# A two-layer decoder with two expert stages on one core: GpSimd's drained steps in halves, routing work at other places

### Which function is being tuned?

```python
# x: (16, 128, 128) float32, 16 batches of 128 tokens; 16 heads of 8
x = layernorm(x + causal_attention(x, L0 weights))
x = layernorm(x + cosine(x Wv + bv, ctx_768 Wt + bt))                # dots / max(|v||t|, 1e-8), 128 x 128 for a batch
# L0 ffn, 8 experts, 2 picks, the second pick sees the first one's output
gate_weights = softmax(x @ gate_W + gate_b)
topk_vals, topk_idx = top_k(gate_weights, 2)
boost = x
for i in range(2):
    eo = expert[topk_idx[i]](boost)                # relu(x W1 + b1) W2 + b2
    outs.append(eo)
    boost = boost + 0.5 * eo
fused = sum(topk_vals[i] * outs[i])
x = layernorm(x + (layernorm(x + fused) * gamma + beta))
x = layernorm(x + causal_attention(x, L1 weights))                   # S = 128, so the window is whole
x = layernorm(x + cross_attention(x, ctx_768))
# L1 ffn, 16 experts, 3 picks, gates renormalised over the picks
x = layernorm(x + sum_k gate_k * expert_k(x))
```

### What does the change do?

`attention_pool` yields twice in a step, and `beside_backs` takes one half step before each of the first 14 scatters (three halves before the first). In layer 0 the first routing's slots begin at (14, 3), and the picks' pieces are taken from (14, 0). In the second attention the first routing of layer 1 runs up to its slots at the same place as before, and its owners and gates at (X1, 0), where the drain begins. In the last expert stage the second routing runs its picks at tile 8 and its slots at tile 9, with the prefix on TensorE at tile 9 in place of 11. The first group of the layer 0 combination is fetched and summed before the second group is fetched, and its statistics and both normalisations are placed at earlier tiles of r1B. The statistics of group 1 move from (14, 3) to (15, 0), and its spread on GpSimd from (14, 2) to (15, 1).

```diff
--- before.py
+++ after.py
@@ -811,6 +811,7 @@
                                                       padded(1 - par, side, 0), ALU.subtract)
                     ins.then_inc(p.v_parts, 1)
                 beside(i, 1)
+                yield i, 0
                 if p is first:
                     cosine_rstd_pool(pool, gates0, i)
                 if live(p, i - 2):
@@ -819,7 +820,7 @@
                                             ALU.pow).then_inc(p.rstd, 1)
 
                 beside(i, 2)
-                yield i
+                yield i, 1
 
             for i in p.steps(1):
                 yield from step(i, i % 2)
@@ -1609,7 +1610,7 @@
         X0, X1 = B, 3 * B
         logged0 = [(gates0.read, r.lo + r.nb) for r in routes0]
         logged1 = [(gates1.kept, gates1.done(2 * B + r.lo + r.nb + 3)) for r in routes1]
-        stats_at = {(14, 3): (1, 0), (16, 2): (1, 1), (18, 1): (2, 0), (20, 1): (2, 1), (20, 3): (3, 0),
+        stats_at = {(15, 0): (1, 0), (16, 2): (1, 1), (18, 1): (2, 0), (20, 1): (2, 1), (20, 3): (3, 0),
                     (22, 1): (3, 1), (23, 1): (4, 0), (25, 1): (4, 1)}
         inner_at = {(15, 2): 1, (19, 1): 2, (21, 1): 3, (24, 0): 4}
         outer_at = {(17, 2): 1, (21, 2): 2, (23, 2): 3, (26, 2): 4}
@@ -1670,7 +1671,7 @@
                     some(attention, 2)
                 if t == 1:
                     pe.wait_ge(gates1.kept, gates1.done(X1))
-                if t == 11:
+                if t == 9:
                     pe.wait_ge(later.y, X1)
                     prefix_pe(pe, routes1[1], bank[7])
 
@@ -1703,8 +1704,10 @@
                 if t == r1A.starts_at:
                     soft_act(act, routes0[1])
                     peaks_act(act, routes0[1])
-                if t == r1B.starts_at + 9:
+                if t == r1B.starts_at + 6:
                     inner0_act(act, fusing, groups[0])
+                if t == r1B.starts_at + 14:
+                    outer0_act(act, fusing, groups[0])
 
             def beside1(i, g):
                 if (i, g) in inner_at:
@@ -1721,13 +1724,12 @@
                     some(attention, 2)
                 if t == 9:
                     soft_act(act, routes1[1])
-                if t == 11:
+                if t == 10:
                     peaks_act(act, routes1[1])
 
             attention = attention_act(act, first, beside0)
             until(attention, (X0, 1))
             tiles_act(act, moe0, beside_tiles0)
-            outer0_act(act, fusing, groups[0])
             attention = attention_act(act, later, beside1)
             until(attention, (X1, 1))
             tiles_act(act, moe1, beside_tiles1)
@@ -1767,10 +1769,11 @@
                     dve.wait_ge(s_late, LATE)
                     nc.vector.tensor_copy(earlier[:], earlier_f)
                     chain["picks"] = picks_dve(dve, routes0[0], rank0, logged0[0])
-                if i == 14 and g in (1, 2):
+                if i == 14 and g in (0, 1):
                     go("picks", 6)
-                if (i, g) == (15, 0):
+                if (i, g) == (14, 3):
                     chain["slots"] = route0_dve(dve, routes0[0], bank[6])
+                    go("slots", 5)
                 if i == 15:
                     go("slots", 5)
 
@@ -1782,9 +1785,9 @@
                     go("picks", 20)
                     chain["slots"] = route0_dve(dve, routes0[1], bank[7])
                     go("slots", 20)
-                if t == r1B.starts_at + 5:
+                if t == r1B.starts_at + 3:
                     stats0_dve(dve, fusing, groups[0], 0)
-                if t == r1B.starts_at + 12:
+                if t == r1B.starts_at + 10:
                     stats0_dve(dve, fusing, groups[0], 1)
 
             def beside1(i, g):
@@ -1797,20 +1800,23 @@
                     go("picks", 6)
                 if (i, g) == (LOGGED + 1, 0):
                     chain["slots"] = route1_dve(dve, routes1[0], bank[4 + (LOGGED + 1) % 2])
-                if i == LOGGED + 1:
-                    go("slots", 5)
+                if i == LOGGED + 1 and g < 2:
+                    go("slots", (5, 4)[g])
+                if (i, g) == (X1, 0):
+                    go("slots", 20)
 
             def beside_tiles1(t):
                 if t < 8:
                     some(attention, 2)
                 if t == 8:
                     chain["picks"] = picks_dve(dve, routes1[1], rank1, logged1[1])
-                if 8 <= t < 11:
-                    go("picks", 6)
-                if t == 11:
+                if t == 8:
+                    go("picks", 20)
+                if t == 9:
                     chain["slots"] = route1_dve(dve, routes1[1], bank[7])
-                if 11 <= t < 15:
-                    go("slots", 5)
+                    go("slots", 9)
+                if 10 <= t < 14:
+                    go("slots", 3)
 
             attention = attention_dve(dve, first, beside0)
             until(attention, (X0, 1))
@@ -1850,7 +1856,7 @@
             def beside_backs(t):
                 if t == 0:
                     some(attention, 2)
-                if t % 2 == 1 and t <= 11:
+                if t <= 13:
                     some(attention, 1)
 
             sends_1 = [(k, b) for k in range(TOP) for b in range(routes1[0].nb)]
@@ -1863,10 +1869,10 @@
             assert begun == len(sends_1)
 
             def beside1(i, late):
-                if (i, late) == (14, 2):
-                    spread0_pool(pool, fusing, groups[1], 0)
                 if (i, late) == (15, 0):
                     fetch0_pool(pool, groups[2], r1B)
+                if (i, late) == (15, 1):
+                    spread0_pool(pool, fusing, groups[1], 0)
                 if (i, late) == (15, 2):
                     full0_pool(pool, fusing, groups[1])
                 if (i, late) == (16, 0):
@@ -1891,16 +1897,15 @@
                     send_pool(pool, routes1[0], send_at[i, late])
 
             attention = attention_pool(pool, first, beside0)
-            until(attention, X0 - 1)
+            until(attention, (X0 - 1, 1))
             back_pool(pool, moe0, r0A, beside_backs)
             pool.wait_ge(routes0[1].placed, 4)
             send_pool(pool, routes0[1], [(0, b) for b in range(routes0[1].nb)])
             back_pool(pool, moe0, r0B, nothing)
-            for group in groups[0:2]:
-                fetch0_pool(pool, group, r1A)
-                if group.i == 0:
-                    beta0_pool(pool, fusing, group)
+            fetch0_pool(pool, groups[0], r1A)
+            beta0_pool(pool, fusing, groups[0])
             sum0_pool(pool, fusing, groups[0])
+            fetch0_pool(pool, groups[1], r1A)
             spread0_pool(pool, fusing, groups[0], 0)
             beta0_pool(pool, fusing, groups[1])
             full0_pool(pool, fusing, groups[0])
```

### What did one profiled run look like?

The page is one execution under the profiler, slowest core; times in us unless marked ns, Lnnn a source line. Parts: engine busy times, 40 slices in busy tenths (PEclk is TensorE's granted clock), DMA queues, the critical chain, the costliest instruction groups (busy, mean ns, idle before and its releaser), DMA issues.

```text
span 852.2 us, 16125 instructions
## 1 busy us (share of the span) xinstructions
PE 691.3 (81%) x4188; PEld 537.6 (63%) x4188; DVE 601.7 (71%) x1671; ACT 572.6 (67%) x2374; POOL 344.0 (40%) x609
## 2 busy tenths in 40 slices
PE   4999999997876957998899999899968788599300
PEld 2667777665665856676666777666756577499300
DVE  3687888887555536687888989988898765244463
ACT  2898878875333535797899999999858744366200
POOL 1123323335365376845532222222217607554383
PEclk9999999999686979999999999999998998799755
DMA  3596000000113443600000000000001214345221
GB/s 100 204 365 200 1 2 1 2 1 23 45 63 110 127 135 94 273 1 2 2 1 2 1 2 1 2 1 2 2 1 35 68 51 123 110 132 147 61 67 40
DMA packets 44417, 55.32 MB, mean 65 GB/s; under 512 B 4068, under 2 KB 39780, under 8 KB 43688
## 3 DMA queue, kind: packets, MB, share of 16 engines
q1 hardware_dynamic: 38104, 40.16, 14.9%
q0 software_dynamic: 5792, 13.41, 5.0%
q10 hardware_dynamic: 432, 0.73, 0.3%
HBM read 38.00 MB, written 28.41 MB: 78 GB/s over the span
## 4 chain that ended last, share of the span: by engine, by line
PE 41%; DVE 15%; POOL 14%; ACT 12%; issue 10%; DMA 4%; DVEq 2%; ACTq 0%; POOLq 0%; SPq 0%
PE bank L553 10%; ACT probs L685 7%; PE bank L579 6%; PE bank L1260 5%; PE bank L560 5%; PE bank L1268 5%; POOL slot_x L1217 5%; DVE neg_max L716 3%; POOL once L1543 3%; ACT probsT_hi L655 2%; POOL slot_b L1368 2%; PE bank L551 2%; PE bank L1252 2%; DVE probsT_lo L722 1%; DVE qg L748 1%
## 5 line engine op out<-in xcount | busy, mean ns | idle before, releaser
L685 ACT ACTIVATE probs<-bank,neg_max 128x128 f32<-128x128 f32 x768 | 272.8, 371 | 64.7 <-DVE neg_max L716 61.5
L553 PE MATMUL bank<-kj,qg 128*128 128x512 f32 x384 | 200.0, 603 | 0.0
L716 DVE TENSOR_REDUCE neg_max<-bank 128x4 f32<-128x512 f32 x192 | 131.8, 687 | 51.5 <-PE bank L553 45.2
L685 ACT ACTIVATION_READ_ACCUMULATOR probs<-bank,neg_max 128x1 f32 x768 | 160.4, 209 | 0.0
L722 DVE TENSOR_TENSOR probsT_lo<-bank,probsT_hi 128x512 fp32r<-128x512 f32 x192 | 131.4, 684 | 17.4 <-ACT probsT_hi L655 16.2
L805 POOL TENSOR_TENSOR v_pad<-v_f,zero_row 128x64 fp32r<-128x64 f32 x96 | 30.4, 338 | 265.7 <-DVE v_f L757 265.7
L579 PE MATMUL bank<-probsT_hi,v_pad 128*128 128x256 f32 x384 | 110.8, 370 | 25.0 <-ACT once L1031 17.5
L1310 ACT ACTIVATE hidT<-bank,wq_buf 128x128 f32<-128x128 f32 x276 | 86.3, 365 | 58.3 <-PE bank L1260 58.0
L560 PE MATMUL bank<-front,probs 128*128 128x128 f32 x768 | 118.9, 278 | 7.6 <-ACT probs L685 6.7
L655 ACT ACTIVATE probsT_hi<-bank 128x512 fp32r<-128x512 f32 x192 | 117.7, 613 | 5.4 <-PE bank L560 5.4
L579 PEld LDWEIGHTS bank<-probsT_hi,v_pad 128*128 128x128 f32 x384 | 63.4, 195 | 68.9 <-issue 40.4
(11 more groups left out here) (204 smaller groups left out, 1167.9 us busy)
## 6 DMA issues: line engine op xcount, KB each, us to landing
slot_x<-in_zeros SPq DMA_DIRECT2D x2, 2816.0 KB, 40.4
pack<-in_pack SPq DMA_DIRECT2D x1, 5136.0 KB, 17.6
xq<-slot_x SPq DMA_DIRECT2D x19, 256.0 KB
slot_y<-eo SPq DMA_DIRECT2D x19, 256.0 KB
pack<-in_pack SPq DMA_DIRECT2D x1, 2568.0 KB, 19.7
slot_x<-in_empty SPq DMA_DIRECT2D x2, 1056.0 KB, 27.4
xq<-slot_x SPq DMA_DIRECT2D x7, 264.0 KB, 3.2
xq<-slot_b SPq DMA_DIRECT2D x7, 256.0 KB, 3.5
```

The lines of the kernel that those rows point to most:

```text
L553: nc.tensor.matmul(bank[slot(g, 2)][:], qg[:, par, g, :], kj[:, par].rearrange("p a b -> p (a b)"), start=not layer.causal, stop=True).the ...
L685: ins = nc.scalar.activation(probs[:, g, j, :], bank[slot(g, 2)][:, j * 128:(j + 1) * 128], ACT.Exp, bias=neg_max[:, g, j:j + 1], accum_ou ...
L716: nc.vector.reduce_max(neg_max[:, g, :], sc, AX, negate=True).then_inc(p.max, 1)
```

### How long did it take before?

| | before |
|---|---|
| median of 3 runs | 858.82 us (855.97 to 860.26) |
| the profiled execution | 854.37 us, span 852.2 us |
| TensorE busy | 691.3 us (81%) |
| VectorE busy | 601.7 us (71%) |
| ScalarE busy | 572.6 us (67%) |
| GpSimd busy | 344.0 us (40%) |
| mean granted TensorE clock | 0.921 of full speed |
| chain that ended last | PE 41%, DVE 15%, POOL 14%, ACT 12%, issue 10%, DMA 4% |

### Faster or slower?

The edit hardly moved the run time (+0.46%).

The changed kernel took 861.00 us (median of 20 runs, 857.24 to 867.02) against 858.17 us (20 runs, 853.98 to 860.61): ratio 1.0046, 95% interval 1.003 to 1.0062. So it is slower, by 2.8 us between the medians and by about 4 us by the ratio: a small loss, but clear of the noise. (Each ratio in this document comes with its interval from all runs of the two kernels, and differs a little from the quotient of the two medians.) The prediction was 851 us with a range of 845 to 858; the result lies above the range, and the time moved the other way.

A forecast was written before the change was run, and what follows sets the result against it. The prediction held that no engine bounds the kernel and the change acts where engines wait for each other. It summed 3 + 2.5 + 0.5 + 2 = 8 us to 851 us, with 845 to 858 holding it 8 times in 10.

The forecast's parts named there:

- first drain: First drain: GpSimd halves in step with the tiles remove the skew behind its 15.4 us wait for cve; about 3 us gained.
- first group: Layer 0 combination's first group, before the second attention: three fetches behind the sum, 3.9 us partly given back; 2.5 us gained.
- owners and gates: Second attention: about 2.6 us of VectorE work moves to the drain; 2 us gained, 1.5 lost, 0.5 net.
- second route: Last expert stage: VectorE's picks and slots in two tiles, not five, hold back 27 scatters less; 2 us gained.
- other side: Counter-case: VectorE's blocks stall tile pipelines, TensorE's clock falls, halves only move the wait; 861 us; slower given 0.07.
- Earlier first slots: Layer 0's first routing: the earlier slots give nothing, because VectorE waits for the prefix instead.

### Why was the prediction wrong?

The main cause of the slower kernel, the largest of three losses, is one line on GpSimd. Layer 0's results are combined in five groups of batches; the spread of group 1 (the small operations that make its scale and shift) was moved behind the fetch of group 2. That fetch waits for the last store of r1B, the last run of tiles of the first expert stage. GpSimd's program runs in order, so the spread waits too, and ScalarE, whose own program has group 1's inner normalisation ahead of the next batch's transposed input, stood idle for 9.3 us instead of 3.9. This line alone, moved in the kernel before, made it 0.62% slower (863.22 against 857.42 us, ratio 1.0062), more than the whole change did (1.0046); put back alone in the changed kernel, it took that from 861.00 to 857.11 us, ratio 0.9986. The Trainium skill, page "Perfetto Trace Analysis", section "Per-engine timelines", says that VectorE, ScalarE and GpSimd have strict first-in-first-out execution. The traces agree: in the changed kernel the statistics that the spread reads were made by 342.7 us, and it started at 350.12, right behind the operations ahead of it.

Point by point:

- **The spread's move was not in the sum, and no reason was given.** The prediction summed four places (first drain 3, first group 2.5, owners and gates 0.5, second route 2 us) and left this one out, though the diff has it. From r1B's last output to the second attention's step 17 (its second batch) it was 15.3 us before, 20.7 after, and 20.6 with the move alone. This is the step that failed first.
- **A row was read at the wrong place.** The prediction put ScalarE's wait of 3.9 us for the shift on the first group's chain. The timeline shows it at 341.67 us, before group 1's inner normalisation. It was the one wait of that kind on the way to the second attention, and the change made it longer. A total of waits without their times does not say whose they are; one line of the timeline does.
- **The new places of group 0's work were not in the sum either, and cost about 4 us.** Statistics and normalisations of the first group now stand inside r1B's tiles. At tile 6 ScalarE waited 1.4 us for the shift and worked 1.65 us, and all that time TensorE had no hidden rows. It idled 3 us, the granted clock then stood at 0.50 (the 1.2 GHz level) from 327 to 334 us, and groups of four matmuls started 0.85 us apart instead of 0.45. The outer normalisation at tile 14 put another 1.6 us ahead of the last two tiles. From r0B's last output to r1B's last it was 36.5 us against 31.6. With the old places put back it was 31.5, and the kernel took 859.26 us, ratio 1.0004. The prediction had such stalls only on its other side, as VectorE's; no run parts the statistics from the two normalisations.
- **First fetch and sum first: gain of 2.5 us forecast, mostly lost before the spread.** Three fetches went behind the sum, but the sum then waited 1.35 us for its own fetch to land, and ended 2.7 us earlier (320.2 against 322.9 us). The three fetches stand ahead of the first group's spread now, and it started only 0.7 us earlier (323.83 against 324.52). What this part is worth in time was not tested alone.
- **Owners and gates: gain of 0.5 forecast, loss found.** The term that was mis-sized is the loss. By the means of the traces with and without this move, the attention got 1.9 us faster, as forecast (2). But the head of the last expert stage got 3.6 us longer, where 1.5 had been allowed: about 2.5 us of VectorE work stands ahead of the low part of the last probabilities and of the first weights, and the granted clock stood at 0.50 there from 689 to 696 us. With this part alone put back, the kernel took 858.62 us, ratio 1.001. The interval (0.9983 to 1.0037) overlaps that of the changed kernel; that it was a loss rests on these two stretches and on the sum below.
- **First drain 3 us: right in size.** With nothing but GpSimd's drained steps in halves the kernel took 856.08 against 857.42 us, ratio 0.997 or about 2.6 us, and the drain was 2.2 us shorter. The way is not quite the one forecast: GpSimd's wait of 15.4 us for `cve` fell to 2.8, but 12.7 us of waits for the tiles' output took its place.
- **Second route 2 us: right in size.** From its first operation to its slots 10.2 us against 12.1; and from the last stage's first output to part B's first, 65.3 to 67.8 us in the five traces that have it, 67.7 to 69.1 in the three that do not. It was not run alone.
- **Earlier first slots, nothing: not contradicted, but the reason was wrong.** VectorE does not wait for the prefix: it has no idle time before it copies the result (197.98 us). Counted from step 12, the slots are ready after 45.9 us instead of 46.3, and the attention gets 1 to 2 us longer. From step 12 to the last output of r0A, the first run of expert tiles, the kernel with the halves alone took 98.5 us, and the five with the earlier slots too 94.9 to 98.9; single traces scatter too much to say what the slots are worth.
- **The other side was given as 861 us, and that it was met is luck.** Stalls of the tile pipelines and the fallen clock were part of it. But it blamed also the picks, the slots and the halves, and a kernel that keeps these is faster than the one before, as the next paragraph says. It too lacked the spread.

With the three losses (spread, places of group 0, owners and gates) undone together the kernel took 850.10 us, ratio 0.9905, a gain of 8.2 us. The terms of the sum that were still in it had been forecast at 7.5 us, so the gains exist about as counted. The sum was wrong by two edits that it put at nothing (by the ratios 0.60% and 0.42%, or 5.2 and 3.6 us) and by one term with the wrong sign (a loss of 0.36%, or 3.1 us, instead of a gain of 0.5); each of the three percentages is uncertain by about 0.3. Open is how the remaining gain of 0.65% beyond the halves divides among the second route, the order of the first fetches, the earlier slots and the later statistics of group 1; no run did one of these alone.

### What carries over to other kernels?

Before moving an operation on an engine that runs in order, look at what stands ahead of it at its new place and what that waits for: 1.6 us of small operations, put behind a fetch that waits for a store, cost 5 us here, because ScalarE's program too had other work behind the wait. Work that ends a chain for a later stage should not be put inside a tile loop unless its input is ready there: here the loop paid its wait, and then a lower clock of TensorE. And sum every move of the diff, the one-line ones too, with the wait's place read from the timeline.

### What did the runs show of the hardware?

- An idle of 3 us on TensorE (324.9 to 327.9 us) was followed by a stretch at the lower clock: 0.50 granted from 328 to 332 us, in the middle of a run of tiles, with groups of four matmuls 0.85 us apart instead of 0.45. The windows of the kernel after (PE, PEld, DVE, ACT and POOL busy, then clock, DMA share, GB/s):

```profile
324.00:328.00 4.00, 0.98 (x10) 0.80 (x8) 0.38 (x2) 2.57 (x9) 2.90 (x6) 0.90 0.56 160
328.00:332.00 4.00, 4.00 (x19) 4.00 (x20) 1.84 (x5) 1.17 (x5) 1.72 (x2) 0.50 0.00 0
```

- Once the attention runs steadily, a shift is kept as it is: from step 17 to step 43 all eight traces took 261.7 to 262.4 us, whatever had happened before.
- GpSimd issued most consecutive indirect DMAs 1.25 to 1.29 us apart, whether they scattered or gathered, and a few 1.34 to 1.38 us apart. Three of them ahead of a small operation held it up by 3.5 to 3.6 us (320.33 to 323.83, 345.31 to 348.89).
- The fetch that waits for r1B's last store started 3.8 to 3.9 us after the start of the VectorE operation that made the stored tile, in the four traces in which it had nothing else to wait for (341.45 to 345.31 us after the change). Before the change the spread (340.07 to 341.6 us) covered the end of this time, and the fetch behind it did not wait for the store.
